# Context rows loaded as 112 and 13 partitions in a cross-attention and ternary FFN kernel

**Profile.** How to read it: one execution, slowest core, us unless ns; L and a number is a source line. 1 busy time by engine, 2 the same in 40 slices (tenths; PEclk the granted TensorE clock), 3 DMA queues, 4 the chain that set the end, 5 groups by cost and what they waited for, 6 DMA issues and landing times.

```text
span 114.2 us, 2489 instructions
## 1 busy us (share of the span) xinstructions
PE 98.7 (86%) x713; PEld 90.0 (79%) x713; DVE 89.5 (78%) x237; ACT 62.2 (54%) x160; POOL 67.9 (59%) x116
## 2 busy tenths in 40 slices
PE   6886879619999999998998998998999999999940
PEld 6766579418999899897997997987989998878520
DVE  0447983618989999999999999999788878669830
ACT  4034675443418185783965868483885575427320
POOL 3222840825698594788688877959869543207440
PEclk9999999985599999999999999999999999999999
DMA  4999699554425354434535354464522230000785
GB/s 104 273 315 297 159 224 269 155 177 157 143 105 159 107 195 148 153 89 186 170 136 171 138 172 135 137 200 143 164 111 85 85 120 0 0 6 0 229 251 162
DMA packets 8600, 17.23 MB, mean 151 GB/s; under 512 B 592, under 2 KB 4288, under 8 KB 8592
## 3 DMA queue, kind: packets, MB, share of 16 engines
q1 hardware_dynamic: 8592, 17.13, 49.4%
HBM read 15.29 MB, written 1.84 MB: 150 GB/s over the span
## 4 chain that ended last, share of the span: by engine, by line
DVE 27%; PE 27%; issue 15%; DMA 15%; POOL 6%; ACT 3%; DVEq 2%; POOLq 1%; SPq 1%; ACTq 0%
PE ps_o_t L426 9%; DMA ctx_t_sb<-ctx_t 8%; DMA x_sb<-x 7%; PE ps_scores L366 4%; DVE z L650 4%; PE ps_att L399 4%; DVE q_t_lo L641 3%; DVE x_sb L761 3%; DVE stats L725 3%; DVE xn L657 2%; DVE stats L666 2%; DVE neg_max L687 2%; PE ps_scores L433 2%; PE ps_probs_t L354 2%; POOL rstd L322 2%
## 5 line engine op out<-in xcount | busy, mean ns | idle before, releaser
L296 POOL TENSOR_TENSOR ctx_t_lo<-ctx_t_sb,ctx_t_hi 128x750 fp32r<-128x750 f32 x15 | 24.8, 1650 | 5.4 <-ACT ctx_t_hi L526 5.4
L426 PE MATMUL ps_o_t<-probs_t,ctx_sb 125*128 125x112 f32 x192 | 25.5, 285 | 0.3 <-issue 0.3
L426 PEld LDWEIGHTS ps_o_t<-probs_t,ctx_sb 125*128 125x128 f32 x192 | 23.9, 200 | 0.7 <-issue 0.7
L526 ACT CAST ctx_t_hi<-ctx_t_sb 128x750 fp32r<-128x750 f32 x16 | 13.2, 826 | 7.5 <-DMA ctx_t_sb<-ctx_t 7.5
L650 DVE TENSOR_SCALAR z<-x_sb,mv,rstd 112x256 f32<-112x256 f32 (+1 forms) x16 | 15.2, 949 | 1.1 <-issue 1.0
L546 ACT ACTIVATE probs<-ps_scores,neg_max 112x375 f32<-112x375 f32 x16 | 9.2, 574 | 12.4 <-DVE neg_max L687 12.4
L553 ACT ACTIVATE y_t<-ps_z_t,wvf_sb,gamma_n 128x112 f32 (+1 forms) x31 | 12.3, 454 | 3.5 <-PE ps_z_t L417 2.7
L313 POOL TENSOR_TENSOR xbv<-x_sb,bv_all 112x256 f32<-112x256 f32 x16 | 13.3, 834 | 0.0
L657 DVE TENSOR_SCALAR xn<-x_sb,mv,rstd 112x256 f32<-112x256 f32 (+1 forms) x16 | 11.9, 743 | 1.3 <-POOL rstd L309 1.2
L307 POOL TENSOR_TENSOR ve<-mv,eps 112x1 f32<-112x1 f32 x16 | 3.6, 227 | 15.4 <-DVE mv L670 15.4
L539 ACT ACTIVATE q_t_hi<-ps_q_t,qk_b 128x224 fp32r<-128x224 f32 x15 | 5.9, 443 | 9.3 <-PE ps_q_t L386 9.3
(11 more groups left out here) (142 smaller groups left out, 234.8 us busy)
## 6 DMA issues: line engine op xcount, KB each, us to landing
ctx_t_sb<-ctx_t SPq DMA_DIRECT2D x16, 375.0 KB, 4.8
ctx_sb<-ctx SPq DMA_DIRECT2D x16, 375.0 KB
out<-out_sb SPq DMA_DIRECT2D x7, 224.0 KB, 2.6
x_sb<-x SPq DMA_DIRECT2D x2, 448.0 KB, 10.3
x_sb<-x SPq DMA_DIRECT2D x1, 672.0 KB, 10.9
wvf_sb<-wvf SPq DMA_DIRECT2D x1, 514.0 KB, 11.1
wqk_sb<-wqk SPq DMA_DIRECT2D x1, 513.0 KB, 4.2
x_sb<-x SPq DMA_DIRECT2D x1, 224.0 KB, 2.7
```

What stands on the lines that cost most here:

```text
L296: nc.gpsimd.tensor_tensor(ctx_t_lo[:, par, :, 0:SK], ctx_t_sb[:, par, :].rearrange("p (k t) -> p k t", k=KD), ctx_t_hi[:, par, :, 0:SK].bi ...
L426: last = nc.tensor.matmul(ps_o_t[:, m * SQ:(m + 1) * SQ], ctx_sb[:, par, j, m * P:(m + 1) * P], probs_t[:, par, j, :], start=(j == 0), sto ...
L526: nc.scalar.copy(ctx_t_hi[:, other, :, 0:SK], ctx_t_sb[:, other, :].rearrange("p (k t) -> p k t", k=KD))\
```

**Timings so far.**

| what | value |
|---|---|
| time, median of 3 runs (lowest to highest) | 116.15 us (115.5 to 117.56) |
| span of the profiled execution | 114.2 us |
| TensorE matmul busy | 98.7 us (86%) |
| VectorE busy | 89.5 us (78%) |
| GpSimd busy, ScalarE busy | 67.9 us, 62.2 us |
| DMA, mean over the span | 151 GB/s, queue q1 busy 49.4% of 16 engines |
| DMA issues | 48: 16 `ctx_t`, 16 `ctx`, 9 stores, 4 `x`, 3 of weights and bias |
| partitions in an issue | 125 in `ctx`; 112 or 128 in all others |
| chain that ended last | VectorE 27%, TensorE 27%, issue 15%, DMA 15% |

**Computes.**

```python
def _L0_xattn_ref(input_seq, condition_seq, Wq, bq, Wk, bk, Wv, bv):
    q = jnp.einsum('bsd,ed->bse', input_seq, Wq) + bq
    k = jnp.einsum('btd,ed->bte', condition_seq, Wk) + bk
    v = jnp.einsum('btd,ed->bte', condition_seq, Wv) + bv
    scores = jnp.einsum('bse,bte->bst', q, k)
    attn = jax.nn.softmax(scores, axis=-1)
    return jnp.einsum('bst,bte->bse', attn, v)
...
x = x + _L0_xattn_ref(_layernorm(x), ctx_1024, Wq, bq, Wk, bk, Wv, bv)
x = x + _L0_ffn_ref(_layernorm(x), weight, gamma, beta)
```

**Patch.** The load of the context by rows is issued as two DMAs, of partitions 0 to 111 and of 112 to 124, into the same tile and on the same semaphore. TensorE waits for twice the count. (`PAIRS` was not used.)

```diff
-    PAIRS = B // 2
+    TP16 = TP - TP % 16
...
             def load_ctx(b, par):
                 at_least(sp, o_t_in_psum, b - 1)
-                sp.dma_start(ctx_sb[:, par, :, :].rearrange("p j d -> p (j d)"), of_batch(ctx_rows, b)).then_inc(ctx_in[par], 16)
+                rows = of_batch(ctx_rows, b)
+                sp.dma_start(ctx_sb[0:TP16, par, :, :].rearrange("p j d -> p (j d)"), rows[0:TP16, :]).then_inc(ctx_in[par], 16)
+                sp.dma_start(ctx_sb[TP16:TP, par, :, :].rearrange("p j d -> p (j d)"), rows[TP16:TP, :]).then_inc(ctx_in[par], 16)
...
                     at_least(pe, probs_t_ready, t + 1)
-                    at_least(pe, ctx_in[par], landed(t, par))
+                    at_least(pe, ctx_in[par], 2 * landed(t, par))
                     at_least(pe, o_t_lo_ready, t)
```

**Effect.** Run time went down by 3.8%.

The changed kernel takes 112.15 us (median of 4 runs, 111.62 to 113.61), the kernel before 116.48 us (4 runs, 115.5 to 117.56). The ratio is 0.9622, with a 95% interval of 0.956 to 0.9684. The profiled execution has a span of 110.2 us against 114.2 us.

A forecast was written before the change was run, and what follows sets the result against it. The prediction took the kernel to be bound by its loads at the start of the pipeline, where the change acts. From 116.15 us it took off 3 us (waits) and 1.5 us (clock): 111.65, forecast as 111.7 us, range 109.3 to 114.6 us.

The forecast's parts named there:

- That a row load lies on 5 engines: Context row loads: 125 rows lie on 5 engines, 25 rows of 3 KB each, taking 4.7 us where even spread needs 1.5.
- The wait, put at 3 us: Pipeline start: ScalarE's waits of 1.39 and 2.94 us go, TensorE sees 2.56 us, some becomes VectorE waits; 3 us gained.
- batch 3's block was to land near 19 us: Pipeline start: two row loads ahead give back about 6.4 us, so batch 3's transposed context, used at 24.14, lands near 19.
- The half-clock stretch, put at 1.5 us: After TensorE's gap: low clock costs busy TensorE 3.4 us; with VectorE 90% busy there too, 1.5 us is gained.
- Nothing afterwards: After the half-clock stretch: VectorE sets a steady pace with the loads off the path, so no gain is expected.

**Why the prediction was right, and the terms in it that were not.**

The time was forecast at 111.7 us, in a range of 109.3 to 114.6 us, from 116.15 us. It was 112.15 us, and the ratio is 0.9622 (0.956 to 0.9684).

**The main cause.** A load of 125 partitions ran on 5 of the 16 DMA engines, 25 rows of 3 KB on each, and while the pipeline filled one such load stood ahead of the transposed context of batch 2 and two ahead of that of batch 3. ScalarE takes its work in a fixed order, so its casts of those two blocks waited 1.39 and 2.94 us, and 0.56 and 1.49 us after the change; the first matmul group of the attention output (`ps_att`) started at 25.35 us before and at 22.23 us after, 3.12 us of the 4.0 us by which the two spans differ. With only the row loads of batches 0 and 1 split, the casts waited 0.2 us and the median was 111.42 us; with those two left whole and the other fourteen split, they waited 6.0 us and the median was 116.09 us, beside 116.04 us for the kernel before on the same chip. In the four kernels profiled with the first two row loads on 5 engines and in their old place (the kernel before, with matmuls added, with batches 2 to 15 split, and with all split into 115 and 10 partitions), the cast of batch 3's block started at 23.41 to 25.14 us; with both split as 112 and 13 it started at 19.13 and 21.02 us. With no load split, but batch 1's rows issued behind batch 3's transposed context, it started at 20.70 us without a wait: the place ahead of it is what delays that block. But batch 4's block was then waited for by 2.99 us, and the median of that kernel was only 0.7 us lower (114.28 beside 114.94 us).

**That a row load lies on 5 engines** was inferred from 592 small packets, as 32 issues of 16 and 16 of 5. It held: split into 112 and 13 partitions there were 976 (16 and 13 engines), into 115 and 10 there were 752 (5 and 10 engines), and the latter took 115.51 us, beside 116.04 us before on the same chip, as before within the spread. Number of partitions and number of engines go together as a divisor does: 125 and 115 give 5, 112 and 128 give 16, 13 gives 13, 10 gives 10. The Trainium skill says this in "DMA: Bandwidth & Descriptors", section "Why a DMA increments its semaphore by 16 and not by 1": the number of engines is the largest one up to 16 that divides the slowest dimension of both sides of the transfer. By that rule 125 partitions are on 5 engines and 112 on 16, and the packet counts here agree for all six sizes.

**The wait, put at 3 us.** The change was to remove ScalarE's waits of 1.39 and 2.94 us, and 3 us of that was to reach the end. It gave 3.12 us at the first `ps_att` group. That the size fits is in part luck, since a step in it failed: batch 3's block was to land near 19 us, and ScalarE got it at 21.02 us, after a wait of 1.49 us that was to be gone. All engines are busy then (share 1.02 at 243 GB/s from 15 to 24.2 us), and the landing differs between executions: with the same loads issued up to there, the kernel that splits only batches 0 and 1 had it at 19.13 us.

**The half-clock stretch, put at 1.5 us: this step failed.** Before, the granted clock fell to 0.50 at the end of TensorE's gap of 2.56 us, which is its level of 1.2 GHz; after, it stays at 1.00, 2.4 GHz. I reckoned that it costs TensorE 3.4 us (its busy time differs by 2.05 us) and that 1.5 us of this is time of the kernel. It was worth nothing that can be seen. From the first to the fourth `ps_att` group, these kernels need the same time. Windows view, one row each of the kernel before, of the one after, of that with only batches 0 and 1 split, of that with 115 and 10 partitions and of that with only batch 1 split; columns are the stretch, its length, the busy time of PE, PEld, DVE, ACT and POOL, the granted clock, DMA share and GB/s:

```profile
25.35:42.98 17.63, 17.09 (x113) 16.56 (x114) 16.37 (x39) 8.59 (x24) 13.32 (x22) 0.82 0.46 143
```

```profile
22.23:39.87 17.64, 15.04 (x114) 13.87 (x114) 16.27 (x39) 8.60 (x24) 13.34 (x22) 1.00 0.55 160
```

```profile
20.34:37.94 17.60, 15.00 (x114) 13.83 (x114) 16.24 (x39) 8.57 (x24) 13.29 (x22) 1.00 0.50 159
```

```profile
24.62:42.28 17.66, 16.61 (x114) 15.83 (x114) 16.30 (x39) 8.61 (x24) 13.36 (x22) 0.86 0.46 143
```

```profile
24.12:41.77 17.65, 17.06 (x113) 16.53 (x114) 16.39 (x39) 8.60 (x24) 13.35 (x22) 0.82 0.49 151
```

At a mean clock of 0.82, 0.86 or 1.00 it is 17.60 to 17.66 us, with VectorE (third busy time) at 16.24 to 16.39 us, 92 to 93% busy, in all five; the kernel with batches 2 to 15 split has 17.66 us at 0.86. Two kernels whose front was changed in another way don't fit in the row, and both at a clock of 1.00: 18.86 us with batch 1's rows issued later, where batch 4's block was waited for by 2.99 us, and 15.58 us with matmuls added, where the first group came 6 us late and VectorE had only 13.23 us of work there. TensorE's busy time falls by 2.05 us when the clock stays up, and its idle time grows by as much. Within the stretch the changed kernel is 5.42 us ahead at the second group and 3.11 us at the fourth: what TensorE wins it gives back. That it waits for VectorE there is argued from VectorE's busy share; the equal lengths are measured. A busy TensorE (10.00 of 10 us at clock 0.81) didn't mean that it set the pace there. Added matmuls were to test this directly, but they ran for 6 us, behind the fall of the clock, and don't tell what the clock costs.

**Nothing afterwards.** With VectorE setting the pace, nothing more was to be won behind the front. This held up to the eleventh group: the lead stays at 3.12 to 3.16 us from the fifth to the eleventh `ps_att` group, though there too the rows had kept five engines busy (the share of 0.3 between peaks), and VectorE was busy for 29.41 of 30 us from 48 to 78 us in the kernel after. It failed at the end, where the last row load is late. TensorE needs it for the last `ps_o_t`, its product of context and probabilities. First the DMA view of the kernel before from 88 to 98 us, where the row load keeps the share at 3 tenths until 94 us; then the start of that `ps_o_t`, as its weight load (PEld), in the kernel before and in the kernel after:

```profile
DMA  3363333110710132333333331000000000000000
```

```profile
94.73 1.42 PEld L426 LDWEIGHTS ps_o_t<-probs_t,ctx_sb 125*128 125x128 f32 x12 [0.19 <-issue]
```

```profile
90.75 1.42 PEld L428 LDWEIGHTS ps_o_t<-probs_t,ctx_sb 125*128 125x128 f32 x12
```

From the fifteenth `ps_att` group to the last it is 2.94 us in both kernels whose late row loads are split into 112 and 13 (the changed one, and the one with batches 2 to 15 split), and 3.14 to 3.50 us in all six others, whose weight load stands idle for 0.16 to 0.53 us ahead of that `ps_o_t`; in the two it doesn't. So the split is worth 0.2 us and more there, 0.23 us between the two profiled executions.

**The 0.9 us behind the eleventh group,** which with the 3.1 us makes up the difference of the spans, wasn't forecast. 0.23 us of it is the last row load. About 0.5 us lies between the eleventh and the twelfth group, which are 5.95 us apart before and 5.46 us after; there the profiled execution of the kernel before waits 0.29 us at `ps_o_t` for something that its trace doesn't name, and ScalarE 0.99 us for a transposed block. Of the other five kernels with late row loads not split into 112 and 13, four have 5.45 to 5.47 us there, and the one with only batches 0 and 1 split has 5.78 us, with ScalarE waiting 0.87 us for such a block. So it comes in some executions and not in others; whether crowded row loads bring it about isn't shown. The rest, 0.15 us, lies behind the twelfth group, and its cause is open too.

So 111.7 us came of a term that was right in size, 3 us, and a wrong one of 1.5 us, the clock, which stood in by luck for what the changed kernel was ahead by beyond it. How much of the measured 3.8% is the front and how much is chance in when loads land can't be told closely from these runs: the times of one kernel spread from 111.62 to 113.61 us after the change, and from 113.41 to 117.56 us before it on one chip.

**What to carry to other kernels.**

Look at how many engines each load uses: a count of small packets that isn't 16 for each issue, or a DMA share that rests at a fixed fraction such as 0.3, shows a load whose partitions don't divide well, and splitting off the remainder, or moving that load behind the ones that are needed sooner, costs one line. It pays where a wait for a load ends on the path, here while the pipeline fills, for the first two of sixteen loads, and by 0.2 us and more for the last. A stretch at half clock need not cost anything, even with TensorE busy all through it; compare the same work at both clocks before you put it into a sum.

**What was not expected of the hardware.**

- The landing of the same loads differed by 1.9 us between two executions (19.13 and 21.02 us for batch 3's block), and with it where TensorE's gap lay: ahead of the first `ps_att` group (2.56 us) in one, ahead of the transposes of batch 1 (3.07 us) in another.
- The split adds 384 small packets, and the engines' mean busy time grew with the same bytes, from 56.4 us (49.4% of 114.2 us) to 59.7 us (54.2% of 110.2 us). By packet that is 105 and 106 ns, where the six other executions have 103 to 107 ns, so single packets didn't take longer beyond that spread.
- A matmul on float32 operands of 128x128 by 128 columns is two instructions (20 calls, 40 instructions), and the 40 held TensorE for 5.95 us at a mean granted clock of 0.72.
